# Second product of the experts: three passes of split parts in place of one fp32 product

## What was changed

The second product becomes three passes of fp32r parts. The upper and lower parts of all eight experts' `w2` are made once, ahead of the tiles, into `acc` (`w2p`, upper and lower side by side); the upper part of `h` meets both in one matmul of 512 columns, the lower part of `h` meets the upper weights in one of 256. The eviction adds the two halves of 512 columns and the bias in two instructions. PSUM has room for one such result, so `psY` is no longer double. ScalarE makes the upper part of `h` in two copies, VectorE the lower part in two subtractions. `hT`, `hp` and `out` move to where `w2` lay, and `table1` clears all of `acc`.

```diff
@@ route: all weights split once @@
     def scalar(act):
-        act.wait_ge(S("gap"), 1)
-        nc.scalar.activation(e2[:, :, :], gap[:, :, :], ACT.Exp).then_inc(S("e2"), 1)
+        act.wait_ge(k.sem("n0_w"), 32 * E)
+        act.wait_ge(k.sem("n0_turned_in"), NB)
+        for e in range(E):
+            nc.scalar.copy(k.w2p[:, e, :, 0, :], k.w2[:, e, :, :]).then_inc(S("w2_high"), 1)
+            if e == 0:
+                act.wait_ge(S("gap"), 1)
+                nc.scalar.activation(e2[:, :, :], gap[:, :, :], ACT.Exp).then_inc(S("e2"), 1)
...
+        for e in range(E):
+            dve.wait_ge(S("w2_high"), e + 1)
+            dve.sem_inc(S("pause"), 1)
+            nc.vector.tensor_tensor(k.w2p[:, e, :, 1, :], k.w2[:, e, :, :], k.w2p[:, e, :, 0, :], ALU.subtract).then_inc(S("w2_low"), 1)
@@ experts, gpsimd @@
-                pool.wait_ge(S("gelu"), t - 1)
+                pool.wait_ge(S("gelu"), 2 * t - 2)
@@ experts, tensor @@
         def down(t, e):
             q = t % 2
-            pe.wait_ge(S("gelu"), t + 1)
-            if t >= 2:
-                pe.wait_ge(S("evicted"), t - 1)
+            pe.wait_ge(S("hp"), 2 * t + 2)
+            if t:
+                pe.wait_ge(S("evicted"), t)
             for s in range(SUB):
                 for c in range(KH):
-                    last = nc.tensor.matmul(psY[q][:, s, :], hT[:, q, c, s * P:(s + 1) * P],
-                                            k.w2[:, bass.ds(e, 1), c, :].rearrange("p o n -> p (o n)"), start=(c == 0), stop=(c == KH - 1))
+                    nc.tensor.matmul(psY[:, s, :], hp[:, q, 0, c, s * P:(s + 1) * P],
+                                     k.w2p[:, bass.ds(e, 1), c, :, :].rearrange("p o v d -> p (o v d)"), start=(c == 0), stop=False)
+                    last = nc.tensor.matmul(psY[:, s, 0:D], hp[:, q, 1, c, s * P:(s + 1) * P],
+                                            k.w2p[:, bass.ds(e, 1), c, 0, :].rearrange("p o d -> p (o d)"), start=False, stop=(c == KH - 1))
             last.then_inc(S("down"), 1)
@@ experts, scalar @@
                 last = nc.scalar.activation(hT[:, q, c, :], psH[q][c], ACT.Gelu, bias=b1s[:, q, c:c + 1])
-            last.then_inc(S("gelu"), 1)
-
-        def clear(t):
-            cols = slice(t * PIECE, min(PADN, (t + 1) * PIECE))
-            nc.scalar.copy(k.acc[:, 0:KD, cols], k.zero[:, :].rearrange("p (h n) -> p h n", h=1).to_broadcast([P, KD, cols.stop - cols.start])).then_inc(S("cleared"), 1)
+                if c % 2:
+                    last.then_inc(S("gelu"), 1)
+                    act.wait_ge(S("gelu"), 2 * t + 1 + c // 2)
+                    act.sem_inc(S("pause"), 1)
+                    nc.scalar.copy(hp[:, q, 0, c - 1:c + 1, :], hT[:, q, c - 1:c + 1, :]).then_inc(S("h_high"), 1)
...
+        act.wait_ge(k.sem("rt_w2_low"), E)
         which = expert_of(ENGINE.Activation, 0)
...
-            clear(t)
@@ experts, vector @@
-            nc.vector.tensor_tensor(out[:, q, :, :], psY[q], b2[:, bass.ds(e, 1), :].to_broadcast([P, SUB, D]), ALU.add).then_inc(S("evicted"), 1)
+            nc.vector.tensor_tensor(out[:, q, :, :], psY[:, :, 0:D], b2[:, bass.ds(e, 1), :].to_broadcast([P, SUB, D]), ALU.add).then_inc(S("half"), 1)
+            dve.wait_ge(S("half"), t + 1)
+            dve.sem_inc(S("pause"), 1)
+            nc.vector.tensor_tensor(out[:, q, :, :], psY[:, :, D:2 * D], out[:, q, :, :], ALU.add).then_inc(S("evicted"), 1)
+
+        def split_h(t):
+            q = t % 2
+            if t >= 2:
+                dve.wait_ge(S("down"), t - 1)
+            for n in range(2):
+                dve.wait_ge(S("h_high"), 2 * t + n + 1)
+                dve.sem_inc(S("pause"), 1)
+                part = slice(2 * n, 2 * n + 2)
+                nc.vector.tensor_tensor(hp[:, q, 1, part, :], hT[:, q, part, :], hp[:, q, 0, part, :], ALU.subtract).then_inc(S("hp"), 1)
...
+            split_h(t)
             if t + 2 < NT:
                 scale(t + 2)
             evict(t, which[t % 4])
@@ table1, scalar @@
-                nc.scalar.copy(k.acc[0:H, KD, cols], k.zero[0:H, :].to_broadcast([H, cols.stop - cols.start])).then_inc(S("cleared"), 1)
+                nc.scalar.copy(k.acc[:, :, cols], k.zero[:, :].rearrange("p (h n) -> p h n", h=1).to_broadcast([P, 3, cols.stop - cols.start])).then_inc(S("cleared"), 1)
```

More of the change, by code:

```diff
@@ L151, in emit @@
         k.ps = k.root.enter_context(nc.psum_tensor("ps", [P, 8, 512], F32))
-        k.acc = k.sb("acc", [P, 3, PADN])
+        k.acc_at = -(-(SBUF_END - k.nc.sbuf_bytes_remaining) // 32) * 32
+        k.sb("acc_arena", [P, 3 * PADN + 8])
+        k.acc = k.nc.alloc_sbuf_tensor_at("acc", [P, 3, PADN], F32, offset=k.acc_at)
         k.ident = k.sb("ident", [P, P])
@@ L192, in emit @@
                 k.w2 = k.at("f0w2", AT_W2, [P, E, KH, D])
+                k.w2p = k.nc.alloc_sbuf_tensor_at("f0w2p", [P, E, KH, 2, D], F32R, offset=k.acc_at)
                 k.share = k.sb("share", [P, NB, 2])
@@ L1989, in experts @@
     S = lambda name: k.sem(f"ex_{name}")
-    spare = k.acc[:, KD, :]
-    PIECE = -(-PADN // NT)
     b1 = k.sb("ex_b1", [P, E, KH])
-    b2 = view(spare, 0, E, D)
+    b2 = view(k.acc[:, KD, :], 2 * E * KH * D - KD * PADN, E, D)
     gamma = k.sb("ex_gamma", [P, KD])
@@ L2000, in experts @@
     xT = k.at("ex_xT", AT_NODES + 16 * KD * HID, [P, 2, KD, ROWS_OF_TILE])
-    hT = view(spare, E * D + 2 * SUB * D, 2, KH, ROWS_OF_TILE)
+    hT = k.at("ex_hT", AT_W2, [P, 2, KH, ROWS_OF_TILE])
+    hp = k.at("ex_hp", AT_W2 + 8 * KH * ROWS_OF_TILE, [P, 2, 2, KH, ROWS_OF_TILE], F32R)
     xp = k.at("ex_xp", AT_XP, [P, 2, 2, KD, ROWS_OF_TILE], F32R)
-    out = view(spare, E * D, 2, SUB, D)
+    out = k.at("ex_out", AT_W2 + 24 * KH * ROWS_OF_TILE, [P, 2, SUB, D])
     ps = k.ps
@@ L2006, in experts @@
     psH = [[ps[:, 2 + 2 * q + c // 2, (c % 2) * ROWS_OF_TILE:(c % 2 + 1) * ROWS_OF_TILE] for c in range(KH)] for q in range(2)]
-    psY = [ps[:, 6 + q, 0:SUB * D].rearrange("p (s d) -> p s d", s=SUB) for q in range(2)]
+    psY = ps[:, 6:6 + SUB, :]
     def values_of(engine, table, t, most, why):
```

## What the kernel has to compute

```python
logits = jnp.einsum('bsd,de->bse', xn, Wr) + br
top_vals, top_idx = jax.lax.top_k(logits, K)            # K = 2 of E = 8
w = jax.nn.softmax(top_vals, axis=-1)
...
for e in range(E):                                      # D = 256, H = 512
    h = jax.nn.gelu(jnp.einsum('bsd,dh->bsh', xn, W1[e]) + b1[e], approximate=False)
    y_e = jnp.einsum('bsh,hd->bsd', h, W2[e]) + b2[e]
    y = y + y_e * w_full[..., e, None]
```

## Where the time went without the edit

| | us |
|---|---|
| median of 3 runs | 3535.67 (3534.58 to 3537.51) |
| the profiled execution's own time | 3544.5 |
| its span | 3542.4 |
| PE, DVE, ACT, POOL busy in the span | 3015.2, 2544.1, 2297.3, 2128.5 |
| PE busy in 1500 to 1700 us (experts) | 199.94 |
| DVE, ACT, POOL busy there | 82.83, 86.46, 136.73 |
| granted clock in 1500 to 1700 us | 1.00 |
| a clear of `acc` in the experts (L2137), mean | 0.389 |
| a clear of `acc` in `table1` (L829), mean | 0.294 |

### One profiled run, no edit

The page is one execution under the profiler, slowest core; times in us unless marked ns, Lnnn a source line. Parts: engine busy times, 40 slices in busy tenths (PEclk is TensorE's granted clock), DMA queues, the critical chain, the costliest instruction groups (busy, mean ns, idle before and its releaser), DMA issues. The chain is left out here.

```text
span 3542.4 us, 82319 instructions
## 1 busy us (share of the span) xinstructions
PE 3015.2 (85%) x22671; PEld 2267.9 (64%) x22671; DVE 2544.1 (72%) x8331; ACT 2297.3 (65%) x8890; POOL 2128.5 (60%) x2224
## 2 busy tenths in 40 slices
PE   7399999999999874999966499999898989864998
PEld 5266666666666553899954266666666666534998
DVE  6288787888787775344455488888888888784777
ACT  3277676777676632444423389989898888863665
POOL 3577777777777256566631677777777777262000
PEclk9599998999899855999988699999999999956999
DMA  7655555555555266322258555555555555242222
GB/s 182 135 142 136 133 142 135 135 143 134 136 141 129 57 210 177 103 78 78 78 164 230 134 145 144 148 139 141 141 146 140 139 140 139 66 156 79 68 68 66
DMA packets 534216, 460.40 MB, mean 130 GB/s; under 512 B 315117, under 2 KB 457059, under 8 KB 533790
## 3 DMA queue, kind: packets, MB, share of 16 engines
q0 software_dynamic: 90400, 250.88, 25.6%
q1 hardware_dynamic: 442429, 204.60, 23.1%
q10 hardware_dynamic: 960, 0.01, 0.0%
HBM read 378.47 MB, written 76.70 MB: 128 GB/s over the span
## 5 line engine op out<-in xcount | busy, mean ns | idle before, releaser
L902 POOL DMA_INDIRECT e1g<-rows,srcE x832 | 832.3, 1000 | 264.8 <-issue 251.6
L1169 DVE TENSOR_TENSOR acc<-acc,ps 128x384 f32 x1664 | 902.4, 542 | 117.1 <-PE ps L1194 78.5
L902 POOL DMA_INDIRECT e0g<-rows,srcE x832 | 810.2, 974 | 260.8 <-issue 249.9
L1181 ACT ACTIVATE e1msg<-e1g,e1wt 128x32 f32<-128x32 f32 x4160 | 904.0, 306 | 48.4 <-PE ps L1194 43.9
L1181 ACT ACTIVATE e0msg<-e0g,e0wd 128x64 f32<-128x64 f32 x2704 | 688.6, 334 | 79.4 <-PE ps L1194 64.5
L1193 PE MATMUL ps<-e1onehot,e1msg 128*128 128x128 f32 x3328 | 591.8, 302 | 70.9 <-DVE e1msg L1143 35.5
L1193 PE MATMUL ps<-e0onehot,e0msg 128*128 128x128 f32 x3328 | 632.0, 316 | 7.8 <-issue 2.1
L1193 PEld LDWEIGHTS ps<-e1onehot,e1msg 128*128 128x128 f32 x3328 | 452.0, 197 | 177.8 <-DVE acc L1169 102.6
L1193 PEld LDWEIGHTS ps<-e0onehot,e0msg 128*128 128x128 f32 x3328 | 470.9, 205 | 120.0 <-issue 67.2
L1194 PE MATMUL ps<-e0onehot,e0wt 128*4 128x128 f32 x1664 | 337.0, 286 | 0.0
L1194 PE MATMUL ps<-e1onehot,e1wt 128*8 128x128 f32 x1664 | 333.3, 283 | 0.0
(11 more groups left out here) (346 smaller groups left out, 4756.9 us busy)
## 6 DMA issues: line engine op xcount, KB each, us to landing
e0relrow<-rel_rows SPq DMA_DIRECT2D x52, 512.0 KB
e1relrow<-rel_rows SPq DMA_DIRECT2D x52, 512.0 KB
ex_xs<-xs SPq DMA_DIRECT2D x56, 257.0 KB, 2.8
e0g<-rows,srcE POOLq DMA_INDIRECT x832
e0edw<-edst SPq DMA_DIRECT2D x832, 3.0 KB
e1g<-rows,srcE POOLq DMA_INDIRECT x832
e1edw<-edst SPq DMA_DIRECT2D x832, 6.0 KB
t_ya<-yab SPq DMA_DIRECT2D x24, 512.0 KB, 6.9
```

Of the source, the lines that this page charges most:

```text
L902: nc.gpsimd.indirect_dma_start(g[:, u, j, :], None, k.rows, bass.IndirectOffsetOnAxis(ap=row, axis=0),).then_inc(S(f"gathered{u}"), 16)
L1169: nc.vector.tensor_tensor(window, window, aggr[j % NSLOT], ALU.add).then_inc(S("added"), 1)
L1181: last = nc.scalar.activation(msg[:, j % NSLOT, h * DH:(h + 1) * DH], g[:, u, j, h * DH:(h + 1) * DH], ACT.Copy, scale=weight(u, j)[:, h, :])
```

## On the chip

The edit cost 0.52% of the run time.

The changed kernel took 3553.81 us (median of 5 runs, 3546.09 to 3557.82) beside 3534.58 us for the kernel before on the same chip (3533.37 to 3537.51): a ratio of 1.0052, with a 95% interval of 1.0040 to 1.0064. By that ratio it is slower by about 18 us; the medians lie 19.2 us apart.

The account below looks back on a forecast made before the run. It took a VectorE and GpSimd loop almost as long as TensorE's round as the bound: gain 0.7, loss 0.84 less slack, round about unchanged. GpSimd's delay added +10 us, giving 3545 us, range 3524 to 3566.

Parts of the forecast that it names:

- TensorE alone would gain 0.7 us a round: Expert stage, second product: its passes fall from 3.61 to about 2.8 us, some 40 us over about 56 rounds.
- The gain is not kept: Expert stage: a loop through VectorE and GpSimd, almost as long as TensorE's round, contains one second product per two rounds.
- The second add costs the loop 0.84 us in two rounds: Eviction in the expert stage: two dependent adds instead of one take about 0.84 us more.
- The slack of that loop: GpSimd's low half ended at 1606.76, the first product began at 1607.00: about 0.2 us slack, two rounds' worth deducted.
- VectorE's extra subtractions: Ahead of scaling: they push the inputs' subtraction onto GpSimd's; half of 0.4 us a round, +10 us in all.
- The weight splits hide, the clears may cost a few microseconds: Around the expert stage: splits ahead hide behind the rows TensorE waits for; wider clears behind may cost a few microseconds.
- The strongest way to the other side: Expert stage: GpSimd's loop has more slack, round about 6.4 us, time about 3516 us; chance of over 0.2% faster 0.20.

## Looking back

### Why the prediction was right on the side and short on the size

The main cause: the change makes the eviction two dependent adds, and the eviction lies in a loop over VectorE and GpSimd that was already as long as TensorE's round. The scatters wait for the eviction, the low half of the next weights comes behind the scatters on GpSimd, and the first product waits for the low half. With nothing but a second add in the eviction the kernel before took 3559.12 us instead of 3533.92; with GpSimd's low half moved ahead of the scatters (and larger buffers for that) the changed kernel took 3528.26 us instead of 3553.81. The 56 tiles took 17.7 us longer, 13.4 of them in the rounds that this loop sets and 4.3 at the last tile. Point by point:

- *TensorE alone would gain 0.7 us a round.* Nearly right: the time from the second product's start to its eviction fell from 3.90 to 3.27 us, 0.63 us a round. The passes together took 2.83 us up to the next transposes, where 2.8 was estimated, but that is in part luck: eight passes of 0.13 us and eight of up to twice that, as the estimate has them, add up to as much as 3.1 us. From start to start a 512-column pass took 0.23 us and one of 256 columns 0.12. (The old product's 3.61 us over 16 passes are 0.226 us each; the 0.216 named is the pace up to the next transposes.)
- *The gain is not kept, because a loop through the eviction, the scatters and GpSimd's low half is almost as long as TensorE's round, and it takes two rounds for one second product.* Right. TensorE waited 35.7 us in all for the low half, where it had waited 1.4 us, and its busy time in 200 us fell from 199.94 to 182.00.
- *The second add costs the loop 0.84 us in two rounds.* Right as to the loop (0.69 to 1.52 us).
- *The slack of that loop is about 0.2 us a round, two rounds' worth of it is taken off.* This step failed. Of the 0.24 us between the low half's end and the first product about 0.15 is the way from one engine to the other: that much is left in the changed kernel where TensorE does wait. The slack was 0.09 us, and it stands once in the two-round loop, not 0.4. With 0.4, the gain of 0.7 and the loss of 0.84 make two rounds 0.26 us shorter, which the prediction called about where it was; with its 0.4 us for GpSimd the terms come to 0.14 us more, about 4 us over the stage. Measured were 0.53 us. Of the 0.39 us between them 0.31 are the slack and 0.07 the smaller gain. That 10 us were forecast and not 4 comes from rounding the 0.26 us away, which happened to bring it nearer.
- *VectorE's extra subtractions push its work onto GpSimd's low half and cost it 0.4 us.* The size was right by luck, the place wrong. The low half took 2.38 us instead of 2.35; the scatters got longer, 1.26 and 1.20 us instead of 1.01 and 1.08, and from the first scatter to the low half's end 5.31 us instead of 4.90. Without the two subtractions for `h` the first scatter was back at 1.01 us, the 56 tiles took 6.9 us less and the kernel 3541.85 us, 12 less. The second scatter stayed at 1.19 us, so at most 0.25 of the 0.41 us are shown to come from them.
- *The weight splits hide, the clears may cost a few microseconds.* They cost about 1 us from the end of routing to the first eviction, and there was no cost for the clears, although one takes 0.53 us instead of 0.29.
- *The strongest way to the other side: GpSimd's loop has more slack than read, and the round is set by VectorE and TensorE at about 6.4 us.* It had less. With the low half ahead of the scatters the round was 6.57 us and not 6.4: the low half then lies beside VectorE's split of `h`, which took 1.6 us on average instead of 1.28, and TensorE waited 14.0 us for it.
- *The last tile* has no term in the prediction. Its second product can't start before VectorE has evicted the one before from the single PSUM result and split `h`. TensorE stood still for 3.15 us, the granted clock fell to 0.53, and the tile took 7.76 us instead of 3.45. In the kernel before with two adds and its two PSUM results it took 3.46 us, and with the split of `h` left out of the changed kernel 6.67.

Taken together: 0.84 and 0.41 us more, 0.63 us less and 0.09 us of slack used up make 0.53 us in two rounds, 0.27 us a round for the rounds read, 14 us over the 54 rounds ahead of the last tile, which grew by 13.4 us. With the last tile's 4.3 us these are the 17.7 us.

### What to carry to other kernels

Before work is taken from the busiest engine, follow the buffers it waits for once around: a loop over other engines that is just as long takes the gain away, and what the change adds to that loop comes out as time. A gap between a producer's end and its consumer's start is not slack until the time of the handover is taken off. On an engine that works in order, put the work that the next product waits for ahead of the work that waits for the last one: this order, with the buffers it needs, turned the change from 18 us slower to about 5 us faster than the kernel before. Look at the last tile too: with one result buffer, work that other products cover in the middle stands open there (4.3 us here).

### What the runs showed of the hardware

A VectorE subtraction with two inputs in SBUF can lengthen a scatter issued by GpSimd beside it: in the changed kernel a scatter that began 0.4 us before the end of a pair of such subtractions took 1.26 us, and 1.01 us with the pair left out. The Trainium skill, page SBUF — State Buffer, section Who interferes with whom, says that a VectorE instruction with two SBUF inputs contends with a GpSimd instruction that reads SBUF. The trace agrees, with these 0.25 us, as far as a scatter, which takes its row numbers from SBUF, is such an instruction. The same section of the Trainium skill's page SBUF — State Buffer tells of a probe in which a `tensor_tensor` did not stall a DMA, and infers that it takes the read interface where the writing of descriptors needs the write interface. Here the instruction that issues the DMA did get longer, and the measurement decides, though no run here shows which part of it waited.

Two subtractions side by side, one on each engine, delay the one that starts second. With the low half ahead of the scatters, VectorE's pair took 1.28 us where it did not overlap GpSimd's subtraction and up to 2.15 us where it started behind it. In the round shown it lay beside it for 0.73 us and took 0.60 us more. In the kernel before, at the stage's start, GpSimd's subtraction started behind VectorE's, lay beside it for 0.53 us and took 2.76 us instead of 2.35, 0.41 more. The scatter above began 0.37 us before the pair's end and took 0.25 us more. In these three the delay is 0.12 or 0.13 us less than the overlap.

TensorE's clock fell behind an idle stretch at the last tile: after a wait of 3.15 us it ran for another 1 us at a granted clock of 1.00 and then at 0.53, and its 512-column pass took 0.63 us instead of 0.40.
